# First feed-forward layer: scales in two steps, a cube on GpSimd, the output through ScalarE and GpSimd

**Profile.** One profiled execution on the slowest core, in us unless ns is written; L12 is line 12 of the kernel. 1 busy time (PEld: TensorE's weight loads), 2 busy tenths in 40 slices (PEclk: granted clock), 3 DMA queues, 4 the chain that ended last, 5 costly groups with the idle time before them and its releaser, 6 DMA issues. The chain is left out here.

```text
span 1699.6 us, 23770 instructions
## 1 busy us (share of the span) xinstructions
PE 1357.9 (80%) x6614; PEld 1011.1 (59%) x6614; DVE 1422.2 (84%) x3130; ACT 937.0 (55%) x1967; POOL 559.2 (33%) x583
## 2 busy tenths in 40 slices
PE   3888548886999777366764893699998999999997
PEld 2444324444788543244633782589886888877776
DVE  5999879984887687699479899989998899988885
ACT  3467746662333263666425441478887888844332
POOL 0000014443110021200006122326775677756642
PEclk8899879997999967688885997899999999999999
DMA  6230020000000040264300100457897988879884
GB/s 220 93 127 13 1 81 1 0 0 1 1 1 0 3 149 1 94 200 164 94 1 0 44 26 0 124 155 229 251 254 208 256 263 251 251 216 262 238 232 143
DMA packets 92337, 197.44 MB, mean 116 GB/s; under 512 B 16040, under 2 KB 25896, under 8 KB 91488
## 3 DMA queue, kind: packets, MB, share of 16 engines
q0 software_dynamic: 27168, 90.98, 19.5%
q1 hardware_dynamic: 65088, 105.56, 19.1%
HBM read 181.04 MB, written 15.47 MB: 116 GB/s over the span
## 5 line engine op out<-in xcount | busy, mean ns | idle before, releaser
L2511 POOL DMA_INDIRECT L3f_gd<-rows,idx x160 | 185.3, 1158 | 175.6 <-DVE L3f_gd L2745 147.4
L2511 POOL DMA_INDIRECT L3f_gu<-in_L_ffn_e_up,idx x160 | 178.2, 1114 | 71.7 <-issue 45.7
L2579 PE MATMUL L3f_o_ps<-L3f_euh,L3f_ath 128*128 128x512 f32 x352 | 146.0, 415 | 13.3 <-DVE L3f_atl L2723 13.2
L2567 PE MATMUL L3f_h_ps<-L3f_xh,L3f_edh 128*128 128x512 f32 (+1 forms) x384 | 144.4, 376 | 7.7 <-DVE L3f_xl L2729 7.7
L1030 POOL TENSOR_TENSOR wgu<-L0f_hid,magic 128x1408 bf16<-128x1408 f32 x16 | 45.2, 2825 | 308.9 <-DVE L0f_hid L1101 308.9
L2567 PE MATMUL L3f_h_ps<-L3f_xh,L3f_edl 128*128 128x512 f32 (+1 forms) x384 | 143.5, 374 | 0.0
L2567 PE MATMUL L3f_h_ps<-L3f_xl,L3f_edh 128*128 128x512 f32 (+1 forms) x384 | 143.5, 374 | 0.0
L2579 PE MATMUL L3f_o_ps<-L3f_euh,L3f_atl 128*128 128x512 f32 x352 | 138.2, 393 | 0.0
L2579 PE MATMUL L3f_o_ps<-L3f_eul,L3f_ath 128*128 128x512 f32 x352 | 137.6, 391 | 0.0
L2551 PE MATMUL L3f_g_ps<-L3f_oh 128*128 128x128 f32 x704 | 99.2, 287 | 46.1 <-DVE L3f_oh L2710 42.3
L2551 PEld LDWEIGHTS L3f_g_ps<-L3f_oh 128*128 128x128 f32 x704 | 94.6, 200 | 54.5 <-issue 45.0
(11 more groups left out here) (584 smaller groups left out, 3727.0 us busy)
## 6 DMA issues: line engine op xcount, KB each, us to landing
L3f_eu<-in_L_ffn_e_up SPq DMA_DIRECT2D x96, 256.0 KB, 5.1
L3f_ed<-in_L_ffn_e_down SPq DMA_DIRECT2D x96, 256.0 KB, 4.8
L2x_ed<-in_L_ffn_e_down SPq DMA_DIRECT2D x32, 256.0 KB, 3.3
rows<-L2x_eo SPq DMA_DIRECT2D x32, 256.0 KB, 2.1
wgu<-in_L_ffn_w_gate_upT SPq DMA_DIRECT2D x4, 1408.0 KB, 8.4
X<-in_x SPq DMA_DIRECT2D x4, 1024.0 KB, 10.2
L0x_V<-in_ctxT SPq DMA_DIRECT2D x8, 512.0 KB, 3.8
L1f_C<-in_ctx SPq DMA_DIRECT2D x2, 2048.0 KB, 13.2
```

Of the source, the lines that this page charges most:

```text
L2511: pool.indirect_dma_start(buf[j % ND][:, :], None, table, bass.IndirectOffsetOnAxis(ap=idx[:, j:j + 1], axis=0)).then_inc(sem[j % ND], 16)
L2567: last = pe.matmul(h_ps[h][:, 0:cols], lhsT=w[h][:, c, :], rhs=x[:, c, 0:cols], start=(c == 0 and m == 0), stop=(c == DC - 1 and m == 2))
L2579: last = pe.matmul(o_ps[a][:, :], lhsT=w[h][:, a * P:(a + 1) * P], rhs=x[h][:, :], start=False, stop=False)
```

**Starting point.**

| | before |
|---|---|
| time, median of 3 (lowest to highest) | 1699.99 us (1697.07 to 1700.08) |
| profiled execution: time, span | 1701.44 us, 1699.6 us |
| VectorE busy, whole span | 1422.2 us (84%) |
| TensorE busy, whole span | 1357.9 us (80%) |
| ScalarE busy, whole span | 937.0 us (55%) |
| GpSimd busy, whole span | 559.2 us (33%) |
| the layer's first and last VectorE instruction start | 219.32 us, 394.08 us |
| first and last multiplication into `hid` start | 235.6 us, 379.9 us |

**Computes.**

```python
def rmsnorm(x, weight, eps=1e-5):
    return x * rsqrt(mean(x * x)) * weight          # eps is added to the mean
def activation_quant(x):
    scale = 127.0 / clip(max(abs(x), axis=-1), 1e-5, None)
    return clip(round(x * scale), -128, 127) / scale
def bitlinear(x, w):                                # w rounded to -1, 0, 1 times one number
    return activation_quant(x) @ weight_quant(w).T
x_norm = rmsnorm(x, norm_weight)
gate, up = split(bitlinear(x_norm, w_gate_up), 2)   # 2 x 1408 columns
hidden = square(relu(gate)) * up
out = bitlinear(hidden, w_down)                     # back to 512 columns
```

**Patch.** The scales are formed otherwise. `least` and `su` are made once for all rows, so that the scale of a token tile takes two dependent VectorE steps and not three, and the scale of the hidden tile too. The cube of the token scale (`s[.., 4]`) is made by GpSimd in three small multiplications and is now multiplied into the hidden columns themselves, whose instruction becomes a scalar_tensor_tensor. `out` leaves VectorE: ScalarE copies the down product from PSUM to `y` with its scale (`put_out`), and GpSimd adds `y` to X (`add_out`), two steps after the tile's down product. GpSimd's loop is unrolled. The normalisation of tiles 0 and 1 is placed between the small steps of the row chain at the start.

```diff
...
         def down(n, h):
             pe.wait_ge(hqT_ready, n + 3)
-            pe.wait_ge(x_ready, n + 2)
+            pe.wait_ge(y_ready, n + 2)
             for f in range(FC):
                 last = pe.matmul(o_ps[:, :], lhsT=hqT[h][:, f, :], rhs=wd_q[f], start=(f == 0), stop=(f == FC - 1))
             last.then_inc(o_ready, 1)
...
     @block.scalar
     def _(act):
-        count_from_two(act, xq_ready, xqT_ready, rl_ready, sq_ready, hqT_ready)
+        count_from_two(act, xq_ready, xqT_ready, rl_ready, sq_ready, hqT_ready, y_ready)
         for n in range(2):
             act.wait_ge(asked, n + 1)
             act.activation(root[:, :], var[:, :], ACT.Sqrt).then_inc(rooted, 1)
...
             act.activation(hqT[h][:, 0:8, :], h_ps[0][:, :, :], ACT.Copy)
             act.activation(hqT[h][:, 8:FC, :], h_ps[1][:, 0:FC - 8, :], ACT.Copy).then_inc(hqT_ready, 1)
+        def put_out(n):
+            act.wait_ge(o_ready, n + 3)
+            act.wait_ge(hs_ready, n + 3)
+            act.wait_ge(x_ready, n + 2)
+            act.activation(y[:, :], o_ps[:, :], ACT.Copy, scale=s[:, bass.ds(n, 1), 7]).then_inc(y_ready, 1)
+
         def one(n, h):
+            if within(n, -1):
+                put_out(n - 1)
             hidden_turned(n, h)
             for j in range(NCH):
                 if within(n, 2):
...
         for j in range(NCH):
             up(1, 1, j)
         steps(act, one)
+        put_out(NT - 1)
     @block.gpsimd
     def _(pool):
-        count_from_two(pool, Wh_ready, Wl_ready, hq_ready)
-        with pool.Fori(0, NT // 2) as i:
-            for h in range(2):
-                n = 2 * i + h
-                pool.wait_ge(hk_ready, n + 3)
-                pool.wait_ge(h_turned, n + 1)
-                pool.tensor_tensor(hq[h][:, :], hid[h][:, :], magic[:, 1:2].to_broadcast([P, F]), ALU.add).then_inc(hq_ready, 1)
-                pool.wait_ge(W_in, 64)
-                pool.tensor_copy(Whs[:, bass.ds(n, 1), :], Wrs[:, bass.ds(n, 1), :]).then_inc(Wh_ready, 1)
-                pool.wait_ge(Wh_ready, n + 3)
-                pool.tensor_tensor(Wls[:, bass.ds(n, 1), :], Wrs[:, bass.ds(n, 1), :], Whs[:, bass.ds(n, 1), :].bitcast(F32),
-                                   ALU.subtract).then_inc(Wl_ready, 1)
+        count_from_two(pool, Wh_ready, Wl_ready, hq_ready, sx_ready, ss_ready, sc_ready, x_ready)
+
+        def at(a, n, k=None):
+            return a[:, bass.ds(n, 1)] if k is None else a[:, bass.ds(n, 1), k]
+
+        def cube(n):
+            pool.wait_ge(ac_ready, n + 3)
+            pool.tensor_tensor(at(s, n, 2), at(s, n, 0), at(su, n), ALU.mult).then_inc(sx_ready, 1)
+            pool.wait_ge(sx_ready, n + 3)
+            pool.tensor_tensor(at(s, n, 4), at(s, n, 2), at(s, n, 2), ALU.mult).then_inc(ss_ready, 1)
+            pool.wait_ge(ss_ready, n + 3)
+            pool.tensor_tensor(at(s, n, 4), at(s, n, 4), at(s, n, 2), ALU.mult).then_inc(sc_ready, 1)
+
+        def add_out(n):
+            pool.wait_ge(y_ready, n + 3)
+            pool.tensor_tensor(X[:, bass.ds(n, 1), :].rearrange("p a c -> p (a c)"), X[:, bass.ds(n, 1), :].rearrange("p a c -> p (a c)"), y[:, :], ALU.add).then_inc(x_ready, 1)
+
+        def one(n, h):
+            if within(n, -2):
+                add_out(n - 2)
+            pool.wait_ge(hk_ready, n + 3)
+            pool.wait_ge(h_turned, n + 1)
+            pool.tensor_tensor(hq[h][:, :], hid[h][:, :], magic[:, 1:2].to_broadcast([P, F]), ALU.add).then_inc(hq_ready, 1)
+            if within(n, -1) and within(n, 2):
+                cube(n + 2)
+            pool.tensor_copy(Whs[:, bass.ds(n, 1), :], Wrs[:, bass.ds(n, 1), :]).then_inc(Wh_ready, 1)
+            pool.wait_ge(Wh_ready, n + 3)
+            pool.tensor_tensor(Wls[:, bass.ds(n, 1), :], Wrs[:, bass.ds(n, 1), :], Whs[:, bass.ds(n, 1), :].bitcast(F32),
+                               ALU.subtract).then_inc(Wl_ready, 1)
+
+        pool.wait_ge(rows_in, 1)
+        for n in range(3):
+            cube(n)
+        pool.wait_ge(W_in, 64)
+        for n in range(NT):
+            one(n, n % 2)
+        for n in range(NT - 2, NT):
+            add_out(n)
     @block.vector
     def _(dve):
-        count_from_two(dve, xn_ready, am_ready, ac_ready, ar_ready, as_ready, xm_ready, hid_ready, hm_ready, hc_ready, hr_ready, hs_ready, hk_ready, x_ready, st_ready)
+        count_from_two(dve, xn_ready, am_ready, ac_ready, as_ready, xm_ready, hid_ready, hm_ready, hc_ready, hr_ready, hs_ready, hk_ready, st_ready)
+        def at(a, n, k=None):
+            return a[:, bass.ds(n, 1)] if k is None else a[:, bass.ds(n, 1), k]
+
+        def weighted(n, h):
+            dve.wait_ge(xq_ready, n + 1)
+            dve.scalar_tensor_tensor(xn[h][:, :], X[:, n, :], at(m, n), nw[:, :], ALU.subtract, ALU.mult).then_inc(xn_ready, 1)
+
+        def largest(n, h):
+            dve.wait_ge(xn_ready, n + 3)
+            dve.tensor_reduce(at(s, n, 0), xn[h][:, :], AX.X, ALU.max, apply_absolute_value=True).then_inc(am_ready, 1)
+
+        def front(n, h):
+            weighted(n, h)
+            largest(n, h)
+
         n = row_stats(dve, stats, m[:, :], var[:, :], w1[:, :], w2[:, :], step, 0)
         dve.wait_ge(step, n)
         dve.tensor_scalar(w2[:, :], var[:, :], 1.0, None, ALU.mult).then_inc(step, 1)
...
         dve.tensor_tensor(w2[:, :], w2[:, :], r1[:, :], ALU.mult).then_inc(step, 1)
         dve.wait_ge(step, n + 2)
         dve.tensor_scalar(var[:, :], w2[:, :], LN_EPS, None, ALU.add).then_inc(step, 1)
-        n = rsqrt(dve, asked, rooted, 2, r2[:, :], var[:, :], root[:, :], w1[:, :], step, n + 3)
+        n += 3
+        dve.wait_ge(step, n)
+        dve.sem_inc(asked, 1)
+        dve.wait_ge(nw_in, 16)
+        weighted(0, 0)
+        dve.wait_ge(rooted, 2)
+        dve.reciprocal(r2[:, :], root[:, :]).then_inc(step, 1)
+        largest(0, 0)
+        dve.wait_ge(step, n + 1)
+        dve.tensor_tensor(w1[:, :], r2[:, :], r2[:, :], ALU.mult).then_inc(step, 1)
+        weighted(1, 1)
+        dve.wait_ge(step, n + 2)
+        dve.tensor_tensor(w1[:, :], w1[:, :], var[:, :], ALU.mult).then_inc(step, 1)
+        largest(1, 1)
+        dve.wait_ge(step, n + 3)
+        dve.tensor_scalar(w1[:, :], w1[:, :], -0.5, 1.5, ALU.mult, ALU.add).then_inc(step, 1)
+        dve.wait_ge(step, n + 4)
+        dve.tensor_tensor(r2[:, :], r2[:, :], w1[:, :], ALU.mult).then_inc(step, 1)
+        n += 5
         dve.wait_ge(step, n)
         dve.tensor_tensor(r2[:, :], r2[:, :], r1[:, :], ALU.mult).then_inc(step, 1)
         dve.tensor_scalar(unit[:, 2:3], unit[:, 1:2], tg[:, gate:gate + 1], None, ALU.mult).then_inc(step, 1)
         dve.wait_ge(step, n + 2)
-        dve.wait_ge(nw_in, 16)
-
-        def at(a, n, k=None):
-            return a[:, bass.ds(n, 1)] if k is None else a[:, bass.ds(n, 1), k]
-
-        def front(n, h):
-            dve.wait_ge(xq_ready, n + 1)
-            dve.scalar_tensor_tensor(xn[h][:, :], X[:, n, :], at(m, n), nw[:, :], ALU.subtract, ALU.mult).then_inc(xn_ready, 1)
-            dve.wait_ge(xn_ready, n + 3)
-            dve.tensor_reduce(at(s, n, 0), xn[h][:, :], AX.X, ALU.max, apply_absolute_value=True).then_inc(am_ready, 1)
+        dve.reciprocal(least[:, :], r2[:, :]).then_inc(step, 1)
+        dve.tensor_scalar(su[:, :], r2[:, :], unit[:, 0:1], None, ALU.mult).then_inc(step, 1)
+        dve.wait_ge(step, n + 4)
+        dve.tensor_scalar(least[:, :], least[:, :], 1e-5 / 127.0, None, ALU.mult).then_inc(step, 1)
+        dve.wait_ge(step, n + 5)
+        dve.sem_inc(rows_in, 1)
+
         def scale(n, h):
+
             dve.wait_ge(am_ready, n + 3)
-            dve.tensor_scalar(at(s, n, 0), at(s, n, 0), at(r2, n), 1e-5, ALU.mult, ALU.max).then_inc(ac_ready, 1)
+            dve.tensor_scalar(at(s, n, 0), at(s, n, 0), 1.0 / 127.0, at(least, n), ALU.mult, ALU.max).then_inc(ac_ready, 1)
             dve.wait_ge(ac_ready, n + 3)
-            dve.reciprocal(at(s, n, 1), at(s, n, 0)).then_inc(ar_ready, 1)
-
-            dve.tensor_scalar(at(s, n, 2), at(s, n, 0), 1.0 / 127.0, unit[:, 0:1], ALU.mult, ALU.mult)
-            dve.wait_ge(ar_ready, n + 3)
-            dve.tensor_scalar(at(s, n, 1), at(s, n, 1), 127.0, at(r2, n), ALU.mult, ALU.mult).then_inc(as_ready, 1)
+            dve.reciprocal(at(s, n, 1), at(s, n, 0)).then_inc(as_ready, 1)
             dve.wait_ge(as_ready, n + 3)
             dve.tensor_scalar(xn[h][:, :], xn[h][:, :], at(s, n, 1), MAGIC, ALU.mult, ALU.add).then_inc(xm_ready, 1)
...
             dve.wait_ge(sq_ready, NCH * n + j + 3)
             if j == 0:
                 dve.wait_ge(hq_ready, n + 1)
-            dve.tensor_tensor(hid[h][:, f0:f0 + fn], rl[k][:, 0:fn], u_ps[k][:, 0:fn], ALU.mult).then_inc(hid_ready, 1)
+                dve.wait_ge(sc_ready, n + 3)
+            dve.scalar_tensor_tensor(hid[h][:, f0:f0 + fn], rl[k][:, 0:fn], at(s, n, 4), u_ps[k][:, 0:fn], ALU.mult, ALU.mult).then_inc(hid_ready, 1)
         def quantise(n, h):
             dve.wait_ge(hid_ready, NCH * n + NCH + 2)
```

(24 more changed lines are left out.)

**Effect.** The edit hardly moved the run time (+0.15%).

| | before | after |
|---|---|---|
| median of 42 runs (lowest to highest) | 1700.08 us (1696.28 to 1704.09) | 1702.9 us (1696.26 to 1709.48) |
| span of the profiled execution | 1699.6 us | 1702.6 us |
| the layer: start of first and last VectorE instruction | 219.32, 394.08 us | 219.52, 397.22 us |
| start of first and last reduction of hid (15 steps apart) | 240.0, 380.4 us | 240.4, 384.2 us |

The ratio of after to before is 1.0015, with an interval of 1.0008 to 1.0022: a little slower. In the profiled executions nearly all of the difference lies in the layer that was changed: it takes 177.7 us and not 174.8, 2.9 us more of 3.0, and the 15 steps between the first and the last reduction take 143.8 us and not 140.4. Start and end of the layer differ by well under 1 us.

What follows compares the result with a forecast made beforehand. VectorE bounds the 9.62 us step; its own falls to 8.4, TensorE (8.2 us of work plus waits) comes up, so 8.6 to 8.7. About 0.95 saved over 13 steps is 12.4 us: 1687.5 us, range 1682 to 1694.

Steps and rivals of the forecast that it cites:

- It holds nobody up: GpSimd in the loop: with the 512-column addition (1.3 us) and cube (0.8), 7.0 us a step, below 8.6.
- VectorE loses the output addition, 0.75 us a step: VectorE in the loop: output addition gone, part of its step falling from 9.62 to 8.4 us.
- The short scales: VectorE's small dependent steps: about 0.4 us less after the reduction of hidden, about 0.25 less for the token scale.
- the three multiplications into hid: VectorE in the loop: as scalar_tensor_tensors 0.745 against 0.678 with 512 columns, so 0.2 us more in all.
- Start and end: Layer's start and end: worth nothing; three more row steps at the start, a longer chain for the last tile.
- The way named for the other side: GpSimd's new work over twice as long, holding up ScalarE and TensorE: 10 us a step, 1705 us; slower 0.04.

**Why the prediction was wrong.**

The forecast was 1687.5 us, 12.5 less, and the kernel took 1702.9 us, 2.8 more than before (1700.08; ratio 1.0015, interval 1.0008 to 1.0022).

- **"It holds nobody up"**, said of GpSimd with its additional work, is the step that failed, and the main cause of the measured outcome. This was said because GpSimd's work, 7.0 us a step, is less than the step. The capacity was judged rightly: the addition took 1.27 us (forecast 1.3), the cube 0.75 us in three instructions (0.8), 6.7 us of work a step with 24.22 us busy in 36. But GpSimd's addition and VectorE's multiplication of hid by its scale (1408 columns in SBUF) didn't run at once. The addition mostly started before the multiplication, by up to 0.6 us, and the multiplication ended 0.76 us after it: it took 1.72 us (median) and not 0.95. With the same addition moved in GpSimd's program to after the cube, where it ran beside the statistics, the multiplication took 0.95 again, the step 9.22 us and not 9.96, and the kernel 1695.12 us (before took 1700.47 us on that chip); with one column added and not 512 it took 1692.93 us; with the output back on VectorE 1692.95 us. These waits are worth 8 to 10 us, more than twice the whole loss against before, and 0.74 of the 1.3 us by which the step missed its forecast. (A smaller one of the same kind, 0.24 us a step, is the scaling of the tokens meeting the end of GpSimd's rounding of hid; it went with the other.)
- **"VectorE loses the output addition, 0.75 us a step"** was right about the work and wrong about the worth, and is the second step that failed. The prediction subtracted it from the step as if VectorE had been the only limit at that place. From VectorE's scaling of the tokens to its third chunk of hid lie 0.6 us of scaling and 1.7 us in which ScalarE rounds the tokens and makes relu and square of that chunk, and in the kernel before VectorE's output addition lay in that time. The link took 2.29 us before, 2.32 with the short scales and the output on VectorE, and 2.28 with all but one column of the addition left out on GpSimd and 0.54 us of VectorE's idle time in the output's place. With the collision away, the step was 9.22 us without the output and 9.23 with it. This is the rest of the miss: 9.22 us against the forecast 8.6 to 8.7.
- **The short scales** were sized about rightly: the two chains became shorter by 0.48 and 0.25 us (forecast 0.4 and 0.25), the three multiplications into hid longer by 0.06 us each (0.736 against 0.678 with 512 columns). Without the move of the output the rest of the change took the kernel to 1692.95 us, 7.5 less. With the move the same shortening of the chain was lost again in waiting: with the output moved and the scales left long, the step was 9.96 us as well.
- **Start and end** were rightly put at nothing: from the layer's first instruction to the first reduction of hid it took 20.7 us before and 20.9 after, from the last reduction to the last statistics 13.7 and 13.0.
- **The way named for the other side** (GpSimd needs over twice the time for its new work and holds up ScalarE and TensorE, 1705 us) came near in its time but not in cause: it needed GpSimd to be more than full at 9.62 us a step, and GpSimd never was; it had 2.2 to 2.6 us idle in front of the addition.

What remains open is which of the waits sets the 9.22 us. TensorE waited 0.6 us for the first chunk of hid and 0.3 us for the rounded tokens there, and VectorE waited for ScalarE at the first chunk (up to 0.25 us) and the third (0.54). With the down product made earlier, the step was 9.15 us with the idle time at other places. That the step is a circle over TensorE, ScalarE and VectorE is argued from these waits and not shown.

The kernel before had a collision of this kind in its trace, in the first instructions of the next layer. Timeline:

```profile
219.74 0.18 DVE L105 TENSOR_SCALAR L0f_m<-L0f_w 128x16 f32<-128x16 f32 x1
...
395.12 3.59 POOL L1186 MEMSET wgu<- 128x2048 f32 x2 [6.89 <-POOLq L89]
...
395.57 1.39 DVE L134 TENSOR_SCALAR L1x_m<-L1x_w 128x16 f32<-128x16 f32 x1
```

The same small instruction on 16 columns, 0.18 us in this layer with GpSimd idle, took 1.39 us beside GpSimd's first memset of two, and ended as that ended (half of 3.59 us after 395.12 is 396.9). A reader who asks what VectorE does while GpSimd's new instruction runs would have found this.

**What to carry to other kernels.**

Before work moves from VectorE to GpSimd, lay the new instruction into the timeline and see which VectorE instruction it will meet: here a multiplication of fp32 columns by a scale, from SBUF to SBUF, waited for its end, and so did an instruction with two inputs in SBUF; reductions, statistics and multiplications that read PSUM didn't. GpSimd having time to spare is not enough, and here it was enough to change the order of GpSimd's own program. And an instruction's time comes off the step only where its engine would otherwise have been waited for: look at the next instruction that needs another engine, and at when that engine's result will be there.

**What the runs showed of the hardware.**

Of VectorE and GpSimd, in the pairs of instructions below, the one that began first went first, and the other's duration grew. Mostly the addition began first. In one step of the changed kernel VectorE was ahead by 0.17 us, and there GpSimd waited first (timeline):

```profile
268.05 0.95 DVE L1166 TENSOR_SCALAR L0f_hid<-L0f_hid,L0f_s 128x1408 f32<-128x1408 f32 x1
...
268.22 1.91 POOL L1053 TENSOR_TENSOR X<-X,L0f_y 128x512 f32<-128x512 f32 x1 [2.48 <-ACT L0f_y L1010]
...
268.92 1.76 DVE L1085 SCALAR_TENSOR_TENSOR L0f_xn<-X,L0f_m,L0f_nw 128x512 f32<-128x512 f32 x1
```

The addition took 1.91 us and not 1.27, the multiplication its plain 0.95. So it is not a sharing at half speed: one waits, the other is untouched. VectorE didn't get off free, though: its next instruction, a scalar_tensor_tensor with two inputs in SBUF, took 1.76 us and not 0.74 and ended 0.55 us behind the addition. GpSimd's rounding of hid shows it too, 2.97 us where it begins 0.16 us after VectorE's scalar_tensor_tensor with two inputs from SBUF (309.84 and 310.00 in the changed kernel) and 2.53 where it meets none, as for the last tile. The statistics (0.69 us), the reductions (0.69 us for 512 columns, 1.62 for 1408) and VectorE's multiplications into hid, with one input from PSUM (0.75 us for 512 columns, 0.61 for 384), kept their times beside GpSimd's work.

The Trainium skill says this in "SBUF — State Buffer", section "Who interferes with whom": VectorE in a mode that uses both its port pairs, which tensor_scalar can enter, and VectorE instructions with two inputs in SBUF, the latter against a GpSimd instruction that reads SBUF, contend with GpSimd for the shared pair, and "Issue order, not op shape, decides who blocks." By all the rows above the trace agrees. The mode itself no trace names; the multiplication took 0.95 us for 1408 columns where the reduction of the same columns took 1.62.
